# The x part of two LSTM steps as rounded products over 128 weight columns, moved with the bias by VectorE

## What was changed

The x part is now computed for a pair of steps at once. The x of two steps of one direction (2 x 64 columns) are the weights of a product, split into a rounded part and a rest; so is Wi. Six rounded products of 512 moving columns (hi·hi, hi·lo, lo·hi for two halves of the contraction) fill one bank, for each direction and each half of the gates. VectorE adds the bias while it moves such a bank, 64 rows at a time, to the place where the h products add to it; for odd steps the rows change halves, so a second copy of the bias with swapped halves is loaded. The h products of g and of o are signalled apart. h is turned by two products of 128 weight columns instead of four of 64, into the zeroed first columns of the bank that the gates i and f came from. The rounded Wi is made by ScalarE in the last four attention slots, its rest by GpSimd and, for one quarter, VectorE; the high part of one direction takes the place of the attention's V, which GpSimd zeroes anew for each expert. Step 0 has no h products. The loops over steps are unrolled on all engines.

```diff
 # TensorE
-                def input_part(t, par, between=None):
...
-                                last = mm(ps[64 * d:64 * d + 64, 2 * par + half, :], xs4[:, par, k, 64 * d:64 * d + 64],
-                                          wl[:, 2 * d, k, half * 512:half * 512 + 512], False, False,
-                                          skip_group_check=True)
...
+                def fill(p, half, d):
+
+                    if half == 0:
+                        pe.wait_ge(x_turned, e * (2 * STEP_PAIRS) + (2 * p + d + 1))
+                    if p:
+                        pe.wait_ge(moved[half], e * T + 2 * p)
+                    held(pe)
+                    n = slice(half * 512, half * 512 + 512)
+                    o = ps[:, 4 + 2 * half + d, :]
+                    for k in (0, 1):
+                        hi, lo = (rounded(xs6[:, p % 2, l, d, k, :]) for l in (0, 1))
+                        w_hi_, w_lo_ = rounded(wi_hi[d][:, k, n]), rounded(wl[:, 2 * d, k, n])
+                        mm(o, hi, w_hi_, k == 0, False)
+                        mm(o, hi, w_lo_, False, False)
+                        last = mm(o, lo, w_hi_, False, k == 1)
+                    last.then_inc(filled, 1)
...
+                def turn_h(t):
+                    pe.wait_ge(h_new, e * T + t + 1)
+                    for k in (0, 1):
+                        turned = mm(ps[:, t % 2, k * P:(k + 1) * P], hstep[:, k * P:(k + 1) * P], ident, False, k == 1,
+                                    skip_group_check=True)
+                    turned.then_inc(h_turned, 1)
+
+                for b in range(4):
+                    for _ in range(WARMING // 2):
+                        mm(ps[:, b, :], avg_bf[:, 0:P], avg_bf.unsqueeze(1).broadcast_to([P, 2, 2 * P]))
...
+                    else:
+                        pe.wait_ge(moved[0], e * T + t + 1)
+                        pe.wait_ge(h_kept, e * T + t)
+                        recur(t, z_if, 0, 2 * DF)
+                        pe.wait_ge(moved[1], e * T + t + 1)
+                        held(pe)
+                        recur(t, z_g, 2 * DF, DF)
+                        recur(t, z_o, 3 * DF, DF)
+                    if t < T - 1:
+                        fill(t // 2 + 1, t % 2, 0)
+                    if t == 0:
+                        fill(1, 0, 1)
+                    turn_h(t)
+                    if 0 < t < T - 1:
+                        fill(t // 2 + 1, t % 2, 1)
 # VectorE
-                def seed(par):
-                    V.tensor_copy(ps[:, 2 * par:2 * par + 2, :],
-                                  bias[:, :].rearrange("p (h n) -> p h n", h=2)).then_inc(seeded, 1)
...
+                def move(t, half):
+
+                    odd = t % 2
+                    for d in (0, 1):
+                        dve.wait_ge(filled, e * FILLS + (4 * (t // 2) + 2 * half + d + 2))
+                        there, here = (slice(64 * r, 64 * r + 64) for r in (d ^ odd, d))
+                        z = ps[here, 2:4, odd * DF:odd * DF + DF] if half else ps[here, odd, :].rearrange(
+                            "p (g n) -> p g n", g=2)
+                        x, b = (v.rearrange("p (g n) -> p g n", g=2) for v in (
+                            ps[there, 4 + 2 * half + d, :],
+                            (bias_swapped if odd else bias)[there, half * 512:half * 512 + 512]))
+                        last = V.tensor_tensor(z, x, b, ALU.add)
+                    last.then_inc(moved[half], 1)
...
+                    dve.wait_ge(gates, k * 3 + (3 * t + 1))
                     V.tensor_tensor(cell[:, :], cell[:, :], gate[:, DF:2 * DF], ALU.mult).then_inc(c_new, 1)
+                    V.memset(ps[:, t % 2, 0:DF], 0.0)
...
+                    V.tensor_copy(hT, ps[:, t % 2, 0:DF]).then_inc(h_kept, 1)
+                    if t + 1 < T:
+                        move(t + 1, 1)
+                    if t + 2 < T:
+                        dve.wait_ge(h_kept, k + (t + 1))
+                        move(t + 2, 0)
 # ScalarE, in the attention slots 28 to 31
+                    A(rounded(wi_hi[d][:, k, :]), wl[:, 2 * d, k, :], ACT.Copy).then_inc(wi_rounded, 1)
 # GpSimd
+                G.memset(vbd[:, :], 0.0).then_inc(v_zeroed, 1)
...
+                    G.tensor_tensor(rounded(x), x, rounded(wi_hi[d][:, k, :]), ALU.subtract).then_inc(wi_rest, 1)
...
+                for t in range(T):
+                    save(t)
+                    p = t // 2 + 2
+                    if t % 2 == 0 and p < STEP_PAIRS:
+                        turn_rounded(turn(p), 2 * p + 4)
+                        turn_rest(turn(p), True)
```

More of the change, by code:

```diff
@@ L136 @@
 PAIRS = 4
+STEP_PAIRS = (T + 1) // 2
+FILLS = 4 * STEP_PAIRS
+X_ROUNDED = 2 * STEP_PAIRS + 2
+ROUND_SLOT = {28: (0, 0), 29: (0, 1), 30: (1, 0), 31: (1, 1)}
+REST_SLOT = {29: (0, 0), 30: (0, 1), 31: (1, 0)}
 IDLE_SLOTS = (29, 30, 31)
@@ L177, in build @@
         enc_sb = sb("enc_sb", [P, width(ENC_COLS)])
+        vbd = sb("vbd", [P, BC * 8 * 32])
+        xs = sb("xs", [P, 16 * P])
         xn = sb("xn", [P, N])
@@ L188, in build @@
         bias = sb("bias", [P, 4 * DF])
+        bias_swapped = sb("bias_swapped", [P, 4 * DF])
         rowsum = sb("rowsum", [P, 7])
@@ L254, in build @@
         z_bits = sem("z_bits")
-        seeded = sem("seeded")
-        SEEDS = T + 1
+        filled = sem("filled")
+        moved = sem("moved_if"), sem("moved_go")
+        wi_in = sem("wi_in_f"), sem("wi_in_b")
+        wi_rounded, wi_rest, wi_last = sem("wi_rounded"), sem("wi_rest"), sem("wi_last")
+        x_rounded = sem("x_rounded")
+        v_zeroed = sem("v_zeroed")
         bias_products = sem("bias_products")
@@ L266, in build @@
         x_turned = sem("x_turned")
-        z_in = sem("z_in")
-        z_lo, z_hi = sem("z_lo"), sem("z_hi")
+        z_if, z_g, z_o = sem("z_if"), sem("z_g"), sem("z_o")
         gates = sem("gates")
@@ L343, in routes @@
             return routed[32 * (c // 2):32 * (c // 2) + 32, (c % 2) * CH:(c % 2 + 1) * CH]
-        (gate, xs, hT), _ = carve(hidden, 0, 4 * DF, 4 * P, DF)
-        xs4 = xs.rearrange("p (r k c) -> p r k c", r=2, k=2)
+        (gate, _, hT), _ = carve(hidden, 0, 4 * DF, 4 * P, DF)
+        xs6 = xs[:, :].rearrange("p (s l d k c) -> p s l d k c", s=2, l=2, d=2, k=2)
+        mix_tb = mixed[:, :].rearrange("p (k b t) -> p k t b", k=2, t=T)
         hT2 = hT.rearrange("p (k c) -> p k c", k=2)
         wl = lstm_sb[:, :].rearrange("p (w k n) -> p w k n", w=4, k=2)
+        wi_hi = [v.rearrange("p (k n) -> p k n", k=2) for v in (enc_sb[:, 0:2 * 4 * DF], vbd[:, :])]
         def v_places(c, half, h, copy):
@@ L378, in _ @@
             with sp.Fori(0, E) as e:
-                sp.wait_ge(proj_kept, e * ALL_KEPT + 1)
+                sp.wait_ge(filled, e * FILLS + 1)
                 sp.dma_start(enc_sb[:, :], encw[e]).then_inc(enc_in, 16)
@@ L387, in _ @@
                     sp.wait_ge(de[c].sem, de[c].before(e))
-                sp.dma_start(lstm_sb[:, :], lstmw[e]).then_inc(lstm_in, 16)
+                for d in (0, 1):
+                    of = slice(2 * d * 8 * DF, (2 * d + 1) * 8 * DF)
+                    sp.dma_start(lstm_sb[:, of], lstmw[e, :, of]).then_inc(wi_in[d], 16)
+                for d in (0, 1):
+                    of = slice((2 * d + 1) * 8 * DF, (2 * d + 2) * 8 * DF)
+                    sp.dma_start(lstm_sb[:, of], lstmw[e, :, of]).then_inc(lstm_in, 16)
                 sp.dma_start(bias[:, :], lstmb[e]).then_inc(lstmb_in, 16)
+                for d in (0, 1):
+                    sp.dma_start(bias_swapped[64 * (1 - d):64 * (2 - d), :],
+                                 lstmb[e, 64 * d:64 * d + 64, :]).then_inc(lstmb_in, 16)
                 sp.wait_ge(proj_kept, e * ALL_KEPT + (ALL_KEPT + 1))
@@ L679, in _ @@
                     project(*x)
-                pe.wait_ge(lstm_in, e * 16 + 16)
-                def input_part(t, par, between=None):
[L685 to L689, removed]
-                                last = mm(ps[64 * d:64 * d + 64, 2 * par + half, :], xs4[:, par, k, 64 * d:64 * d + 64],
-                                          wl[:, 2 * d, k, half * 512:half * 512 + 512], False, False,
-                                          skip_group_check=True)
-                            if half == 1 and k == 0 and between:
-                                between()
-                    last.then_inc(z_in, 1)
@@ L698, in step @@
[L698 to L717, removed]
-                    else:
-                        input_part(t + 1, 1 - par, turn_h)
@@ new lines, in z_of, with recur @@
+                def z_of(t, at, w):
+                    if at < 2 * DF:
+                        return ps[:, t % 2, at:at + w]
+                    return ps[:, at // DF, t % 2 * DF:t % 2 * DF + w]
+                def recur(t, signal, at, w):
+                    for k in (0, 1):
+                        for d in (0, 1):
```

(172 more changed lines are left out.)

8 lines of the change are left out of this document (1 added, 7 removed).

## What the kernel has to compute

```python
def step(carry, xt):                      # for each direction, 49 steps, batch 64, Wi and Wh 256 x 1024
    h, c = carry
    zg = xt @ Wi + h @ Wh + b
    i, f, g, o = jnp.split(zg, 4, axis=-1)
    c = sigmoid(f) * c + sigmoid(i) * jnp.tanh(g)
    h = sigmoid(o) * jnp.tanh(c)
    return ((h, c), h)
...
hf = _lstm_dir(h, wif, whf, bf)
hb = _lstm_dir(h[:, ::-1], wibk, whbk, bbk)[:, ::-1]
```

## The kernel as it stood

| | before |
|---|---|
| time, median of 3 runs | 3256.24 us (3255.41 to 3257.77) |
| profiled execution, its own time | 3250.17 us |
| span of the profiled execution | 3248.4 us |
| TensorE (PE) busy | 3000.8 us (92%) |
| VectorE (DVE) busy | 1793.3 us (55%) |
| ScalarE (ACT) busy | 1451.5 us (45%) |
| GpSimd (POOL) busy | 658.0 us (20%) |
| chain of waits that ended last | PE 78%, DVE 12%, ACT 6% |
| 473.4 to 832 us (LSTM, first expert) | PE busy 358.5 of 358.6 us, granted clock 1.00 |

### Its profile

One profiled execution on the slowest core, in us unless ns is written; L12 is line 12 of the kernel. 1 busy time (PEld: TensorE's weight loads), 2 busy tenths in 40 slices (PEclk: granted clock), 3 DMA queues, 4 the chain that ended last, 5 costly groups with the idle time before them and its releaser, 6 DMA issues.

```text
span 3248.4 us, 61213 instructions
## 1 busy us (share of the span) xinstructions
PE 3000.8 (92%) x23296; PEld 1763.4 (54%) x23296; DVE 1793.3 (55%) x2807; ACT 1451.5 (45%) x2792; POOL 658.0 (20%) x1081
## 2 busy tenths in 40 slices
PE   7638999999999999999999899999999899999996
PEld 3325763333795763333696773333597674333496
DVE  3673964444365974444355884444465784444455
ACT  2536752222467662222356673222356773222354
POOL 0011531111101541111100451111200452111100
PEclk9758999999999999999999999999999999999998
DMA  3000020000000010000000011000000011000000
GB/s 146 0 0 1 3 103 0 0 0 0 1 1 2 2 63 41 0 0 0 1 1 1 2 61 43 0 0 0 1 1 2 2 39 47 0 0 0 0 1 20
DMA packets 6882, 47.48 MB, mean 15 GB/s; under 512 B 672, under 2 KB 1320, under 8 KB 5032
## 3 DMA queue, kind: packets, MB, share of 16 engines
q1 hardware_dynamic: 6696, 44.83, 3.6%
HBM read 43.23 MB, written 1.61 MB: 14 GB/s over the span
## 4 chain that ended last, share of the span: by engine, by line
PE 78%; DVE 12%; ACT 6%; issue 4%; DMA 0%; POOL 0%; SPq 0%; ACTq 0%; POOLq 0%; DVEq 0%
PE ps L404 76%; DVE memory L959 2%; DVE memory L961 2%; DVE memory L970 2%; PE ps L619 1%; DVE memory L784 1%; ACT memory L1270 1%; ACT memory L1260 1%; DVE memory L972 0%; ACT dec_sb L1243 0%; ACT memory L1243 0%; DVE lstm_sb L789 0%; DVE memory L952 0%; DVE lstm_sb L936 0%; ACT L1112 0%
## 5 line engine op out<-in xcount | busy, mean ns | idle before, releaser
L404 PE MATMUL ps<-lstm_sb,hidden 128*64 128x512 f32 x6272 | 1379.3, 592 | 7.3 <-POOL hidden L1461 7.3
L404 PEld LDWEIGHTS ps<-lstm_sb,hidden 128*64 128x64 f32 x6272 | 443.2, 137 | 793.6 <-issue 683.1
L1307 ACT ACTIVATE hidden<-ps 128x512 f32<-128x512 f32 x196 | 117.0, 597 | 723.4 <-PE ps L404 719.3
L1455 POOL COPY memory<-hidden 128x128 f32 (+1 forms) x196 | 80.3, 410 | 1204.0 <-DVE hidden L1018 1204.0
L1005 DVE TENSOR_TENSOR cell<-cell,hidden 128x256 f32<-128x256 f32 x196 | 83.3, 425 | 331.0 <-ACT hidden L1307 331.0
L1439 POOL TENSOR_TENSOR memory<-memory 128x784 f32<-128x784 f32 x128 | 194.8, 1522 | 262.8 <-DVE memory L972 262.8
L992 DVE COPY ps<-bias 128x1024 f32<-128x1024 f32 x200 | 243.1, 1217 | 0.4
L404 PE MATMUL ps<-lstm_sb_rounded,hidden_rounded 128*128 128x392 f32 x768 | 227.9, 344 | 2.2 <-ACT memory L1112 2.2
L1007 DVE TENSOR_TENSOR hidden<-hidden 128x256 f32<-128x256 f32 x196 | 83.3, 425 | 210.4 <-ACT hidden L1309 210.4
L404 PE MATMUL ps<-mixed_rounded,hidden_rounded 128*128 128x392 f32 x576 | 175.0, 369 | 19.9 <-DVE memory_rounded L1045 17.9
L404 PE MATMUL ps<-lstm_sb_rounded,dec_sb_rounded 128*128 128x392 f32 x544 | 185.7, 341 | 0.0
(11 more groups left out here) (270 smaller groups left out, 5025.8 us busy)
## 6 DMA issues: line engine op xcount, KB each, us to landing
lstm_sb<-in_lstmw SPq DMA_DIRECT2D x4, 4096.0 KB, 13.7
dec_sb<-in_decw SPq DMA_DIRECT2D x4, 1926.5 KB, 7.0
memory<-in_patches SPq DMA_DIRECT2D x4, 1568.0 KB, 15.9
enc_sb<-in_encw SPq DMA_DIRECT2D x4, 1416.0 KB, 10.6
mixed<-in_patches SPq DMA_DIRECT2D x4, 784.0 KB, 16.4
bias<-in_lstmb SPq DMA_DIRECT2D x4, 512.0 KB, 14.4
out<-acc SPq DMA_DIRECT2D x1, 1568.0 KB, 5.2
lstm_sb<-in_tokw SPq DMA_DIRECT2D x1, 676.5 KB
```

The source lines that it names most:

```text
L404: return pe.matmul(o, l, r, start=start, stop=stop, **kw)
L1307: A(gate[:, 0:2 * DF], ps[:, 2 * par, :], ACT.Sigmoid).then_inc(gates, 1)
```

## Measured

The kernel needs nearly the same time, 0.45% more.

The changed kernel takes 3271.95 us (median of 5 runs, 3264.66 to 3272.34) against 3256.24 us before (5 runs, 3253.29 to 3260.6). The ratio is 1.0045, 95% interval 1.0032 to 1.0058: slower by about half a per cent, 14 to 16 us. The profiled execution has a span of 3262.8 us, against 3248.4 before. Both profiled executions are quick ones of their kernel (3264.66 us where the other four took 3272, and 3250.17 before), so the traces' difference of 14.4 us is close to that of the medians, but neither trace is a median execution.

What follows compares the result with a forecast made beforehand. TensorE bounds the 7.35 us step; cut to 6.7 us, it yields to the gate chain, near 7.1. Saving 0.25 to 0.28 us over 192 steps gives about 50, against 8 for rounding: 3212 us, range 3188 to 3250.

Steps and rivals of the forecast that it cites:

- TensorE fills the step before: LSTM step before the change: sixteen products of 0.43 us make 6.9, turning h adds 0.48; TensorE never rests in 7.35 us.
- The chain through the gates: LSTM step, from first h product: sigmoid at 1.94, tanh of g after 2.8, h ready near 5.25 us; takes over as bound.
- the memset: Chain through the gates in the LSTM step: waiting behind the new memset adds some 0.1 us before h is ready.
- The second x group, 1.38 us: TensorE, between turning h (0.48 us) and the next h product: second x group takes 1.38, next h product near 7.1 us.
- its strongest way to a slower kernel: Rounded 512-column products at 0.31 us instead of 0.23, or equal bubbles at new waits: step 8.0, kernel about 3385 us; slower 0.11.
- VectorE off the path, narrowly: LSTM step: four sums, about 2.5 us, replace the 1.22 us seed, ending some 0.4 us before the next first gate product.
- 8 us for rounding the weights in the attention: Rounding x weights in last attention slots and late split of x before first step: perhaps 2 us an expert, 8 in all.
- its step of 7.1 us: LSTM step after the change: next h product starts near 7.1 us, saving 0.25 to 0.28 a step, about 50 over 192.

## Looking back

### Why the prediction was wrong

Forecast was 3212 us, faster by 44; measured was 3272 us, slower by 14 to 16. The main cause of the slower outcome is that the step became only 0.06 us shorter, because TensorE's second x group takes 1.55 us between the turning of h and the next h products, while two costs on VectorE, its gate product slowed by GpSimd in 84 of 192 intervals and the centring of dw2 in four, add more than that gives. With GpSimd's subtraction moved to the next step and the centring spread over three steps, all work kept, the kernel took 3247.9 us, 0.3% less than the kernel before (ratio 0.9970, 0.9958 to 0.9983) instead of 0.45% more.

- **TensorE fills the step before** held: its interval was 7.347 us in all steps.
- **The chain through the gates** held: h ready 5.25 us behind the first h product was forecast, 5.20 measured (the forecast's own terms add to 5.19). The tanh of g starts at 2.85 us, where 2.8 was forecast, while TensorE still works on the o products (to 3.59). VectorE's product with it starts 0.11 us behind its end, before it was 0.03: the memset costs 0.1 us at most, as forecast.
- **The second x group, 1.38 us**, between the turning of h and the next h products, is the term of the step that was sized too small: it measured 1.55. The decoder's products of 392 columns, 0.178 us apart, gave 0.23 for 512, and 0.233 was measured, but only within a group. The first and last of the group behind the turn take 0.31, so it lasts 1.55 us. That made the step 7.28 instead of 7.1 us: 0.18 x 192 = 35 us. With three products instead of six in a group it took 0.86 us, so 0.16 us hang on the group and not on the number of its products. The prediction did name, as its strongest way to a slower kernel, products of 0.31 us throughout or bubbles at the new waits, 0.9 us a step; what came was a fifth of that, and not at the waits.
- **VectorE off the path, narrowly** failed in two ways. The moves cost 0.70 us each, about 2.83 for a step, not 2.5, and VectorE was free 0.2 us before the gate product, not 0.4. In itself that cost nothing: with half the columns moved the steps stayed at 7.28 and 7.47 us. But the three operations of the centring, 1.0 us, had lost their room: 1.36 us x 4 = 5.5 us. And the prediction counted VectorE's operations at the durations they had in the kernel before, without looking at what GpSimd does at the same time. GpSimd's new subtraction (2.14 us in every second step) lies over the gate product, which is on the path: 0.21 x 84 = 17.6 us.
- **8 us for rounding the weights in the attention** were probably too many: in the profiled executions all that lies outside the 192 intervals grew by 3.4 us, and by the medians by some 5 (15.7 less the 11.0 of the intervals). How much too many is open, for this part differs by several us from one execution to another: in the trace of the kernel with only the subtraction moved, which does the same work there, it is 7.4 us longer than in that of the changed kernel, of which 4.2 lie ahead of the first expert's first copy of the turned h (487.91 against 483.73 us). Before the change that copy started at 483.64.

For the profiled executions the parts add up: 35 + 17.6 + 5.5 - 4.6 = 53.5 us, of a gap of 58 between the 44 us forecast as gain and the 14.4 us by which the span grew. The rest lies in the rounding of the forecast: its step of 7.1 us and its 8 us give 39 us of gain, not 44.

Turning h by two products of 128 columns gave nothing by itself: from the first of these products to the copy of h 0.75 us pass, before it were 0.69 (703.36 to 704.05).

What makes the first and the last product of a group dearer stays open. It is not the waits on semaphores between groups. In step 0, where four groups follow each other, the distance stays 0.23 us across their border (472.86 to 474.21 is the first group, `vbd` begins the next):

```profile
474.21 0.39 PE L424 MATMUL ps<-enc_sb_rounded,xs_rounded 128*128 128x512 f32 x1
...
474.44 0.39 PE L424 MATMUL ps<-vbd_rounded,xs_rounded 128*128 128x512 f32 x1
...
474.67 0.39 PE L424 MATMUL ps<-lstm_sb_rounded,xs_rounded 128*128 128x512 f32 x1
```

What differs at the dear ends is that the neighbour is a plain float32 product; for the last one it also has 64 weight columns instead of 128. A plain neighbour alone does not make the last one dear. In step 0 the last product stands right before the turning of h, which is plain too but has 128 weight columns, and the distance is 0.23 us:

```profile
482.86 0.39 PE L424 MATMUL ps<-vbd_rounded,xs_rounded 128*128 128x512 f32 x1
483.09 0.61 PE L424 MATMUL ps<-const_sb,hstep 128*128 128x128 f32 x4
```

Where the weight columns change, both borders are dearer in the trace's single records: the last h product (256 columns) is 0.31 us ahead of the first x product and 0.21 ahead of another h product, and the last x product is 0.32 ahead of the first h product. The first product of a group is dear behind the turn as well, and behind a pause (480.25 to 480.55, 0.30 us, in step 0 of the changed kernel). No run separates these causes. The Trainium skill, page "TensorE: Matmul & The Clock Gate", section "Back-to-back issue gap", gives 216 ns for an isolated product of 512 columns and 131 ns in a sustained stream; it names no figure for rounded float32 products. The 233 ns within a group are near the first, and no row here shows the second.

### What to carry to other kernels

When one engine's work is cut, work out the next bounds from rows as well. Here TensorE's new sum with the ends of its groups (3.60 + 1.50 + 0.47 + 1.55 = 7.12 us), the chain to the end of the group behind the turn (7.28) and VectorE's round (about 7.06, from the kernel with half the products) all lay within 0.3 us of the old 7.35, so little could be won and anything small could turn it. Work handed to GpSimd is not free when it reads SBUF while VectorE runs a two-input operation on the path: place it where VectorE reads from PSUM or waits. A short chore of VectorE that hid in its idle time (here the centring) has to be looked for again whenever VectorE gets more to do.

### What the runs showed of the hardware

- Rounded products of 512 columns with a new weight load each start 0.233 us apart within a group. In the group between the turn of h and the h products of 64 weight columns the first and the last take 0.31, so six cost 1.55 us and three 0.86. Right before the turn, with 128 weight columns, the last takes 0.23.
- A VectorE product of 256 columns with both inputs in SBUF takes 0.42 us, and 0.61 to 0.74 when it meets GpSimd's subtraction; a split of 96 columns goes from 0.24 to 0.52. Moves that read x from PSUM and the bias from SBUF are not slowed at all, beside the same GpSimd work.
- A move of 512 columns on 64 partitions takes 0.70 us and one of 256 columns 0.43, as much as 256 columns on all 128 partitions take elsewhere (0.42): in these rows the time goes by columns, and half the partitions save nothing.
